# Token selection, attention and mixture of experts on one core: the second mean taken out of the weights, the opening loads and the expert biases laid elsewhere

## The chip, the cores and the metric

The kernel runs on one core of one Trainium2 chip. The metric is the device time of one execution in microseconds (us). The core has five engines that take their instructions in order and wait for each other through semaphores: TensorE (PE: matmuls and transposes into PSUM), VectorE (DVE), ScalarE (ACT), GpSimd (POOL) and SyncE (SP, which here only issues DMAs). PEld is TensorE's loading of weights.

## The reference, cut to what matters

```python
h = tok(x, w, b)           # scores = x.w + b; the 204 best of 256 rows per batch, times sigmoid(score)
h = h + attn(layernorm(h)) # one head, D = 64, softmax over 204 rows, with a row mask
h = h + ffn(layernorm(h))

def ffn(x):                # x: 32 batches x 204 rows x 64
    mu = mean(x); var = mean((x - mu)**2)
    xn = (x - mu) * rsqrt(var + EPS) * gamma + beta
    logits = xn @ Wr + br                       # 8 experts, the best two of each row, softmax of these
    for e in range(8):
        h = gelu(xn @ W1[e] + b1[e])            # 64 -> 128
        y = y + (h @ W2[e] + b2[e]) * w_full[..., e, None]   # 128 -> 64
```

The argument of `ffn` has just been through a layernorm, so two normalisations stand behind one another; the kernel does them as one, with the eps of both in its variance.

## The kernel before, in words

All work is float32. The 32 batches are cut into 8 units of 4 batches. A unit's rows lie across the free axis, features across the partitions: two batches share the 128 partitions (the `halves`, 64 each), and two pairs `pr` of them follow one another, so that a unit is a tile of 128 x 408 (`C` = 408, `S` = 204).

The first part of the kernel is a pipeline of 8 stages, s = 0 to 7, written out by hand, each engine with its own order of calls (PE from line 984, DVE from 1289, ACT from 698, POOL from 509, SP from 367). Stage s does for unit s: the selection by one-hot matmuls (`select_z`, L821, and `select`, L832), q and k (`project`, L856), v (`values`, L866), scores (L877) and their row maxima (`row_max`, L1160) and exponentials (`softmax`, L632). For the unit before it: the transposes of the exponentials (`turn_exp`, L889), the copies of them (`copy_ET`), `attend` (L900), `copy_OT` (L650), the denominators (`one_over_den`, `turn_den`), and on POOL `scale_out` and `residual` (L488), which leave the unit in the tile `H`. For the unit two stages back: `centre2` (L912), which multiplies `H` with `center` (identity less a mean over each block of 64), `squares2`, `variance2` (L917) and 1/std on POOL (L476). For the unit three stages back: `turn_std2`, a write of 1/std to HBM and a read of it spread over partitions (`rbc2`), and `normalise2` (L1186) on DVE, which multiplies the centred unit, still in PSUM, with `rbc2` into `uT`. DVE also compares the scores of the next unit (`compare`, L1123, `one_hot`, L1132) and has sums, gates and `statistics` (L1142) of the unit after that.

Ahead of stage 0 lies the opening: loads of x and of the tok weight, which SP broadcasts to all partitions as `w_bc` (L294, the first DMA of its queue) and ACT as `b_col` (L542); `statistics(0)`, then `weigh0`, `score_sum(0)` and `score_sum(1)` on DVE, and `weigh(1)` and `weigh(2)` (L432) ahead of `inverse_std(0)` and `normalise(0)` on POOL.

At the end of stage 1 PE works out what beta adds in the experts (`expert_bias`, L788: 8 matmuls of one column), in the router, and turns b1 and b2 (`prepare_ffn`, L791 to L793). ACT multiplies W1 with gamma (`prepare_ffn`, L577), DVE the router weight (`prepare_router`, L1192).

The second part, from line 1031, runs 64 steps k (unit, expert): `hidden` (L952), gelu (L673), `second` (L967), a weighting on DVE (L1264), a sum on POOL (L499). Into its steps the last units' `centre2`, `variance2` and routing are laid. 

## Time and profile before

| | |
|---|---|
| median of the runs shown (two: 241.26 and 284.97 us) | 263.12 us |
| the profiled execution's own time | 242.04 us |
| its span, first to last instruction | 240.2 us |
| mean granted TensorE clock | 0.986 |
| busy: PE, DVE, POOL, ACT | 91%, 69%, 62%, 59% |

The profile is of one execution, at 242.04 us. A row of a timeline merges instructions of one kind that follow one another: its start, how long it lasted, its engine, its line, and in brackets how long the engine stood idle before it and for whom it waited. A float32 matmul leaves two records.

### The profile page before, as it was taken

To read this page: it belongs to the slowest core of one execution; us is meant where nothing else is said; L and a number is where in the kernel's file an instruction comes from. 1 tells how busy PE (TensorE), PEld (TensorE's weight loads), DVE (VectorE), ACT (ScalarE), POOL (GpSimd) and SP (SyncE) were. 2 spreads that over 40 slices of the span, in tenths; PEclk is the share of its full clock that TensorE was granted. 3 is DMA by queue.
4 is the path that set the end of the run, shared out by engine and by line. 5 is a ranking of instruction groups with operands and counts; after the bars stand their busy time and mean duration, and the time that the engine had idled before them with its cause. 6 is when DMAs were issued, how large, how long until landed. Compare 5 with 4: busy or idle time off the path is not lost.

```text
span 240.2 us, 5179 instructions
## 1 busy us (share of the span) xinstructions
PE 219.0 (91%) x1610; PEld 123.9 (52%) x1610; DVE 166.1 (69%) x550; ACT 140.9 (59%) x343; POOL 148.7 (62%) x192
## 2 busy tenths in 40 slices
PE   0568799999999989999999999999999999999991
PEld 0346568676767757767534444354443534433420
DVE  4999989689998999765835463754657365483362
ACT  2523957676767657576675455555647556466630
POOL 2768576649896949540635984585655546556662
PEclk9999997999999999999999999999999999999997
DMA  4245650133323221112935806716575492855811
GB/s 113 45 134 162 106 156 14 61 111 93 110 61 103 77 85 36 39 29 61 221 71 144 193 0 155 163 40 175 112 196 131 119 239 61 188 112 130 178 27 35
DMA packets 18564, 25.72 MB, mean 107 GB/s; under 512 B 4970, under 2 KB 15594, under 8 KB 18538
## 3 DMA queue, kind: packets, MB, share of 16 engines
q10 hardware_dynamic: 6256, 13.50, 23.2%
q1 hardware_dynamic: 12282, 11.90, 19.0%
q8 instruction: 13, 0.21, 0.4%
q14 instruction: 13, 0.11, 0.2%
HBM read 23.43 MB, written 1.96 MB: 106 GB/s over the span
## 4 chain that ended last, share of the span: by engine, by line
PE 54%; DVE 4%; DMA 3%; issue 2%; ACT 2%; SPq 0%; ACTq 0%; DVEq 0%
PE PD L952 19%; PE PD L967 17%; DMA rbc<-rstd2d 3%; PE PD L900 2%; PE PD L928 2%; PE PD L977 2%; PE PD L889 2%; PE PD L912 1%; PE PD L877 1%; PE PD L917 1%; PE PD L935 1%; PE PD L821 1%; PE PD L832 1%; DVE ye L1264 1%; ACT E L632 1%
## 5 line engine op out<-in xcount | busy, mean ns | idle before, releaser
L1264 DVE SCALAR_TENSOR_TENSOR ye<-PD,b_col,mb 128x408 f32<-128x408 f32 x64 | 41.0, 641 | 48.9 <-PE PD L967 48.1
L499 POOL TENSOR_TENSOR acc<-acc,ye 128x408 f32<-128x408 f32 x52 | 54.6, 1049 | 30.8 <-DVE ye L1264 27.9
L673 ACT ACTIVATE hid<-PD,b_eff 128x816 f32<-128x816 f32 x64 | 56.6, 935 | 27.1 <-PE PD L952 23.1
L952 PE MATMUL PD<-uT,w_g 64*128 64x408 f32 x256 | 53.0, 530 | 0.4 <-ACT hid L673 0.4
L967 PE MATMUL PD<-hid,w_sb 128*64 128x408 f32 x256 | 51.1, 519 | 0.2 <-DVE ye L1264 0.2
L632 ACT ACTIVATE E<-PD,nmax 102x204 f32<-102x204 f32 x64 | 26.8, 436 | 15.5 <-DVE nmax L1160 15.5
L967 PEld LDWEIGHTS PD<-hid,w_sb 128*64 128x64 f32 x256 | 15.5, 136 | 32.0 <-issue 26.7
L952 PEld LDWEIGHTS PD<-uT,w_g 64*128 64x128 f32 x256 | 21.9, 186 | 19.3 <-ACT hid L673 6.1
L476 POOL TENSOR_TENSOR rstd<-veps,neg_half 102x8 f32<-102x8 f32 x8 | 13.1, 1639 | 20.8 <-DVE veps L1182 20.8
L1123 DVE SCALAR_TENSOR_TENSOR ahead<-srow,score,PD 128x256 bf16<-128x256 f32 x56 | 23.0, 476 | 0.0
L1160 DVE TENSOR_REDUCE nmax<-PD 102x2 f32<-102x408 f32 x32 | 17.1, 576 | 2.2 <-PE PD L877 1.2
L821 PE MATMUL PD<-pick,XZ 128*64 128x204 f32 x128 | 15.2, 387 | 2.2 <-POOL XZ L470 2.0
L877 PE MATMUL PD<-kT,qT 64*102 64x204 f32 x128 | 15.0, 352 | 2.0 <-DVE v L1151 1.6
L889 PE MATMUL PD<-ident,E 102*102 102x102 f32 x128 | 14.7, 260 | 1.8 <-ACT E L632 1.2
L499 POOL TENSOR_TENSOR acc<-H,ye 128x408 f32<-128x408 f32 x8 | 8.4, 1046 | 12.3 <-DVE ye L1264 12.3
L1132 DVE TENSOR_TENSOR pick<-row_no,PD 128x1632 f32<-128x1632 f32 (+1 forms) x9 | 15.0, 1666 | 0.7
L900 PE MATMUL PD<-ET,v 102*64 102x204 f32 x128 | 14.6, 349 | 0.0
L642 ACT ACTIVATE ET<-PD 102x816 f32<-102x816 f32 x15 | 12.9, 863 | 2.3 <-PE PD L889 2.2
L432 POOL TENSOR_TENSOR xw<-X,w_bc 128x512 f32<-128x512 f32 x7 | 9.2, 1314 | 7.7 <-DMA X<-in_x 7.7
L463 POOL TENSOR_TENSOR inv<-spread,neg_half 128x8 f32<-128x8 f32 x8 | 13.3, 1666 | 0.6
L889 PEld LDWEIGHTS PD<-ident,E 102*102 102x102 f32 x128 | 12.4, 136 | 2.3 <-ACT E L632 2.2
L632 ACT ACTIVATION_READ_ACCUMULATOR E<-PD,nmax 102x1 f32 x64 | 13.5, 211 | 0.0
(162 smaller groups left out, 344.8 us busy)
## 6 DMA issues: line engine op xcount, KB each, us to landing
mb<-mixd ACTq DMA_DIRECT2D x28, 408.0 KB, 5.7
srow<-scored SPq DMA_DIRECT2D x7, 512.0 KB, 4.4
rdbc<-rdend SPq DMA_DIRECT2D x16, 102.0 KB, 2.8
rbc<-rstd2d SPq DMA_DIRECT2D x16, 102.0 KB, 2.8
mb<-mixd SPq DMA_DIRECT2D x4, 408.0 KB, 6.5
X<-in_x ACTq DMA_DIRECT2D x6, 256.0 KB, 3.0
out<-y SPq DMA_DIRECT2D x7, 204.0 KB
w_raw<-in_L_ffn_W SPq DMA_DIRECT2D x2, 256.0 KB, 5.7
```

The lines of the kernel that those rows point to most:

```text
L499: pool.tensor_tensor(acc[n % 4][:, :], H[:, n, :] if e == 0 else acc[n % 4][:, :], ye[k % 4][:, :], ALU.add)\
L632: last = act.activation(E[pr][:, p, qt, :], S_ps[pr][:, p, qt * S:(qt + 1) * S], ACT.Exp, bias=nmax[pr][:, p * R + qt:p * R + qt + 1], sca ...
L673: act.activation(hid[k % 4][:, :, :], hid_ps[k % 2][:, :, 0:C], ACT.Gelu, bias=b1_eff[:, e:e + 1]).then_inc(hid_ok, 1)
L821: last = pe.matmul(z_ps[halves[p], cols(pr, 0, R)], XZ[u % 2][:, g, :], pick[u % 2][:, g, :], start=(t == 0), stop=(t == T - 1))
L877: last = pe.matmul(S_ps[pr][:, p, qt * S:(qt + 1) * S], qT[halves[p ^ pr], pr, qt * Q:(qt + 1) * Q], kT[halves[p ^ pr], pr, :], start=True ...
L889: last = pe.transpose(ET_ps[:, p, kt * S + qt * Q:kt * S + (qt + 1) * Q], E[pr][:, p, qt, kt * Q:(kt + 1) * Q], ident[0:Q, 0:Q])
L900: last = pe.matmul(OT_ps[halves[p], cols(pr, 0, R)], v[u % 2][:, pr, kt, p, 0:D], ET[pr][:, p, kt * S:(kt + 1) * S], start=(kt == 0), stop ...
L952: last = pe.matmul(hid_ps[k % 2][:, p, 0:C], w1_g[halves[p], e, :], uT[halves[p], n, :], start=True, stop=True)
L967: last = pe.matmul(y_ps[k % 2][halves[p], :], w2_sb[:, e, :], hid[k % 4][:, p, :], start=True, stop=True)
L1123: dve.scalar_tensor_tensor(out=ahead[:, g, :], in0=line, scalar=score[u % 3][:, g:g + 1], in1=order[:, (1 - t) * P:(1 - t) * P + N], op0=A ...
L1160: dve.tensor_reduce(nmax[pr][:, p * R:(p + 1) * R], S_ps[pr][:, p, :].rearrange("q (r s) -> q r s", r=R), AX.X, ALU.max, negate=True).then ...
L1264: dve.scalar_tensor_tensor(out=ye[k % 4][:, :], in0=y_ps[k % 2], scalar=b2_col[:, e:e + 1], in1=mb[n % MB][:, e, :], op0=ALU.add, op1=ALU. ...
```

## The change

1. The opening. `w_bc` and `b_col` are no longer broadcast by DMA. POOL issues two small DMAs (64 values and one) into `tok_col`, PE turns these into a PSUM tile by two transposes of a broadcast column, and DVE copies it to `wb_bc`. The load of x is now the first DMA on SP's queue. On DVE `statistics(0)` stands behind `score_sum(0)`, and `gate_value(0)` before `score_sum(1)`; on POOL `weigh(2)` stands behind `normalise(0)`.
2. The mean. `W1` times gamma is multiplied with `center` on PE (`centre_experts`, in stage 2: four quadrants of 64 x 64, twice 512 columns) and copied by ACT over `w1_raw` (`copy_centred`); the router weight likewise (`centre_router`, at the end of stage 1, behind a multiplication on DVE). `normalise2` then multiplies `H` itself, in SBUF, with `rbc2`. What `centre2` makes serves the variance alone, and so its PSUM bank comes free sooner: waits for `u_ok` become waits for `rstd2T_ok`, and `turn_den` loses one.
3. `centre2` of units 0 to 5 is four matmuls of 64 x 64 on 204 columns, each in its own quadrant of the array, in place of one of 128 x 128 on 408; units 6 and 7, in the second part, keep the one.
4. `expert_bias` is cut in four calls of two experts, between the matmuls of stage 1.
5. ACT copies `OT` between the exponentials of the two pairs, no longer within those of the second, and in stage 7 behind all; PE has `attend(6, 1)` behind `variance2`, and at the end `hidden(0)`, `turn_exp(7, 1)`, `logits(1)` where it had `logits(1)`, `turn_exp(7, 1)`, `hidden(0)`.

```diff
         @block.sync
-            sp.dma_start(w_bc[:, :], tok_w.partition_broadcast(P)).then_inc(wbc_in, 16)
             load_x0(sp, 0)
...
         @block.gpsimd
+            pool.dma_start(tok_col[:, 0:1], tok_w.unsqueeze(1)).then_inc(tok_in, 16)
+            pool.dma_start(tok_col[0:1, 1:2], tok_b.unsqueeze(1)).then_inc(tok_in, 16)
             pool.wait_ge(dve_prep, 1)
...
             weigh(1)
-            weigh(2)
             pool.wait_ge(dve_prep, 2)
             inverse_std(0)
             normalise(0)
+            weigh(2)
             apply_gate(0)
...
         @block.scalar
+            def copy_centred():
+                act.wait_ge(w1cp_ok, 1)
+                act.wait_ge(pe_prep, 3)
+                act.activation(w1_c[:, :, :].rearrange("p e h -> p (e h)"), w1c_ps.rearrange("p b c -> p (b c)"), ACT.Copy)\
+                    .then_inc(act_prep, 1)
...
                     copy_ET(u, 1)
+                if s == 2:
+                    copy_centred()
...
                 softmax(s, 0)
-                softmax(s, 1, [0])
-                if (u := unit(s, 1)) is not None:
+                if (u := unit(s, 1)) is not None and s < UNITS - 1:
                     copy_OT(u)
-                softmax(s, 1, [1])
+                softmax(s, 1)
+                if s == UNITS - 1:
+                    copy_OT(s - 1)
...
         @block.tensor
+            def centre_experts():
+                pe.wait_ge(w1g_ok, 1)
+                pe.wait_ge(exp_ok, 4)
+                pe.wait_ge(scoreT_ok, 4)
+                rows = w1_g[:, :, :].rearrange("p e h -> p (e h)")
+                for bank in range(2):
+                    for i, p in enumerate(halves):
+                        last = pe.matmul(w1c_ps[halves[i ^ bank], bank, :], center[p, p],
+                                         rows[p, bank * 512:(bank + 1) * 512], start=True, stop=True)
+                last.then_inc(w1cp_ok, 1)
+
+            def centre_router():
+                pe.wait_ge(wrg_ok, 1)
+                for p in halves:
+                    last = pe.matmul(wrc_ps[p, :], center[p, p], wr_g[p, :], start=True, stop=True)
+                last.then_inc(pe_prep, 1)
...
             def centre2(u):
                 pe.wait_ge(h1_ok, u + 1)
                 if u <= 1:
                     pe.wait_ge(dve_prep, 7)
+                    pe.wait_ge(wr_ok, 1)
                 else:
-                    pe.wait_ge(u_ok, u - 1 if u < UNITS - 2 else u)
-                if u + 1 < UNITS - 1:
-                    pe.wait_ge(rdenT_ok, u + 2)
-                pe.matmul(c2_ps[u], center[:, :], H[:, u, :], start=True, stop=True).then_inc(c2p_ok, 1)
+                    pe.wait_ge(rstd2T_ok, u - 1 if quad[u] else u)
+                if not quad[u]:
+                    pe.matmul(c2_ps[u].rearrange("p a c -> p (a c)"), center[:, :], H[:, u, :], start=True, stop=True).then_inc(c2p_ok, 1)
+                    return
+                pe.wait_ge(rdenT_ok, u + 2)
+                for pr in range(2):
+                    for p in range(2):
+                        last = pe.matmul(c2_ps[u][halves[p ^ pr], pr, :], center[halves[p], halves[p]],
+                                         H[halves[p], u, cols(pr, 0, R)], start=True, stop=True)
+                last.then_inc(c2p_ok, 1)
...
                 values(s)
+                if s == 1:
+                    expert_bias(0, 2)
                 scores(s, 0)
...
                     attend(u, 0)
+                if s == 1:
+                    expert_bias(2, 4)
                 scores(s, 1)
-                if (u := unit(s, 1)) is not None:
+                if s == 1:
+                    expert_bias(4, 6)
+                if (u := unit(s, 1)) is not None and s < UNITS - 1:
                     attend(u, 1)
+                if s == 1:
+                    expert_bias(6, NE)
+                    prepare_ffn()
+                    centre_router()
...
-                if s == 1:
-                    pe.wait_ge(rdenT_ok, 1)
-                    expert_bias(0, NE)
-                    prepare_ffn()
+                if s == UNITS - 1:
+                    attend(s - 1, 1)
                 turn_exp(s, 0)
 
+            hidden(0)
+            turn_exp(UNITS - 1, 1)
             logits(1)
-            turn_exp(UNITS - 1, 1)
-            hidden(0)
...
         @block.vector
             def normalise2(u):
                 dve.wait_ge(rb2_in, 32 * (u + 1))
-                dve.tensor_tensor(uT[:, u, :], c2_ps[u], rbc2[:, :], ALU.mult).then_inc(u_ok, 1)
+                dve.wait_ge(h1_ok, u + 1)
+                dve.tensor_tensor(uT[:, u, :], H[:, u, :], rbc2[:, :], ALU.mult).then_inc(u_ok, 1)
...
+                dve.tensor_scalar(wr_g[:, :], wr_raw[:, :], gamma_col[:, 0:1], None, ALU.mult).then_inc(wrg_ok, 1)
...
-            statistics(0)
+            dve.wait_ge(wbp_ok, 1)
+            dve.tensor_copy(wb_bc[:, :], wb_ps).then_inc(wb_ok, 1)
+            weigh0()
+            score_sum(0)
+            statistics(0)
...
                     statistics(u)
+                if s == 1:
+                    prepare_router()
```

On TensorE, the end of stage 1 before the change (E are the exponentials, OT and v attention, w_raw is W1, b_nat are b1 and b2):

```order
L877 MATMUL PD<-kT,qT 102x204 x4
L900 MATMUL PD<-ET,v 64x204 x4
L877 MATMUL PD<-kT,qT 102x204 x4
L900 MATMUL PD<-ET,v 64x204 x4
L788 MATMUL PD<-beta_col,w_raw 128x1 x8
L791 MATMUL PD<-wr_raw,beta_col 102x8
L792 MATMUL PD<-ident,b_nat 128x8
L793 MATMUL PD<-ident,b_nat 128x8
L889 MATMUL PD<-ident,E 102x102 x8
```

and the same place after it, from the same scores on:

```order
L909 MATMUL PD<-kT,qT 102x204 x4
L934 MATMUL PD<-ET,v 64x204 x4
L805 MATMUL PD<-beta_col,w_raw 128x1 x2
L909 MATMUL PD<-kT,qT 102x204 x4
L805 MATMUL PD<-beta_col,w_raw 128x1 x2
L934 MATMUL PD<-ET,v 64x204 x4
L805 MATMUL PD<-beta_col,w_raw 128x1 x2
L808 MATMUL PD<-wr_raw,beta_col 102x8
L809 MATMUL PD<-ident,b_nat 128x8
L810 MATMUL PD<-ident,b_nat 128x8
L826 MATMUL PD<-wr_g,center 64x8 x2
L921 MATMUL PD<-ident,E 102x102 x8
```

The one block of eight one-column matmuls has become four of two (the first stands ahead of these rows), and the centring of the router is new, between the small matmuls and the transposes of stage 1.

On VectorE, the boundary of stages 1 and 2, before:

```order
L1142 BN_STATS stat<-X 128x6 x8
L1197 COPY b_T<-PD 128x8
L1198 COPY b_col<-PD 128x8
L1200 TENSOR_TENSOR br_eff<-PD,br_bc 102x8
L1201 TENSOR_TENSOR b_eff<-PD,b_T 128x8
L1192 TENSOR_SCALAR wr_bd<-wr_raw,gamma_col 64x8 x2
L1167 RECIPROCAL rden<-den 102x8
```

and after (wr_g is the router weight times gamma, which TensorE's L826 waits for):

```order
L1198 BN_STATS stat<-X 128x6 x8
L1248 TENSOR_SCALAR wr_g<-wr_raw,gamma_col 128x8
L1258 COPY b_T<-PD 128x8
L1259 COPY b_col<-PD 128x8
L1261 TENSOR_TENSOR br_eff<-PD,br_bc 102x8
L1262 TENSOR_TENSOR b_eff<-PD,b_T 128x8
L1252 COPY wr_bd<-PD 64x8 x2
L1223 RECIPROCAL rden<-den 102x8
```

The multiplication with gamma has moved ahead of the copies, directly behind the statistics, and TensorE now waits for it.

On TensorE in stage 2, before and after (w_g is W1 times gamma; the last row of the first and the seventh of the second are `centre2`):

```order
L889 MATMUL PD<-ident,E 102x102 x8
L832 MATMUL PD<-pick,X 64x204 x8
L841 MATMUL PD<-ident,rden_qk 8x102
L856 MATMUL PD<-zT,wq_bd 64x204 x4
L856 MATMUL PD<-zT,wk_bd 64x204 x4
L912 MATMUL PD<-H,center 128x408
```

The same place in the changed kernel:

```order
L921 MATMUL PD<-ident,E 102x102 x8
L819 MATMUL PD<-w_g,center 64x512 x4
L866 MATMUL PD<-pick,X 64x204 x8
L873 MATMUL PD<-ident,rden_qk 8x102
L888 MATMUL PD<-zT,wq_bd 64x204 x4
L888 MATMUL PD<-zT,wk_bd 64x204 x4
L951 MATMUL PD<-H,center 64x204 x4
```

Four matmuls of 512 columns are added once, and the form of `centre2` changes here and in stages 3 to 7.

## Rows read from the trace of the kernel before

**Rows 1.** The page: span, busy time by engine, granted TensorE clock in 40 slices

```profile
span 240.2 us, 5179 instructions
...
PE 219.0 (91%) x1610; PEld 123.9 (52%) x1610; DVE 166.1 (69%) x550; ACT 140.9 (59%) x343; POOL 148.7 (62%) x192
...
PEclk9999997999999999999999999999999999999997
```

**Rows 2.** Windows: us; busy time of PE, PEld, DVE, ACT, POOL; clock; DMA; GB/s

```profile
54.30:66.30 12.00, 11.98 (x121) 8.45 (x117) 11.18 (x42) 8.57 (x28) 10.31 (x17) 1.00 0.33 101
...
122.50:229.00 106.50, 106.32 (x600) 46.38 (x598) 57.30 (x166) 61.94 (x91) 66.06 (x62) 1.00 0.56 133
```

**Rows 3.** Timeline of TensorE, stage 3: start us, us, engine, line, operation, shapes, records

```profile
57.18 0.57 PE L856 MATMUL PD<-zT,wq_bd 64*64 64x204 f32 x8
57.58 0.53 PE L856 MATMUL PD<-zT,wk_bd 64*64 64x204 f32 x8
58.12 0.92 PE L912 MATMUL PD<-H,center 128*128 128x408 f32 x2
58.88 1.06 PE L866 MATMUL PD<-wv_bd,zT 128*102 128x132 f32 x8
```

**Rows 4.** Timeline of TensorE, end of stage 1 and start of stage 2

```profile
36.42 1.94 PE L788 MATMUL PD<-beta_col,w_raw 64*128 64x1 f32 x16
...
38.70 1.54 PE L889 MATMUL PD<-ident,E 102*102 102x102 f32 x8
...
40.16 2.59 PE L821 MATMUL PD<-pick,XZ 128*64 128x204 f32 x16
...
42.80 0.86 PE L889 MATMUL PD<-ident,E 102*102 102x102 f32 x8
...
43.59 1.60 PE L832 MATMUL PD<-pick,X 128*64 128x204 f32 x16
```

**Rows 5.** Windows: the clock at the start of stage 2

```profile
39.00:40.00 1.00, 1.00 (x8) 0.90 (x6) 1.00 (x4) 0.59 (x1) 0.96 (x1) 0.50 0.00 0
```

**Rows 6.** Timeline of the opening

```profile
1.25 0.41 SPq L280 DMA_DIRECT2D X<-in_x  x1
...
5.67 1.11 DVE L1142 BATCH_NORM_STATS2 stat<-X 128x6 f32<-128x64 f32 x8 [2.03 <-DMA X<-in_x]
...
6.89 2.83 POOL L432 TENSOR_TENSOR xw<-X,w_bc 128x512 f32<-128x512 f32 x2 [4.06 <-DMA X<-in_x]
...
9.98 0.43 DVE L1123 SCALAR_TENSOR_TENSOR ahead<-PD,score,tie 128x256 bf16<-128x256 f32 x1
```

**Rows 7.** The DMA view: kilobytes, us from issue to landing

```profile
X<-in_x SPq DMA_DIRECT2D x1, 128.0 KB, 4.4
...
b_col<-in_L_tok_b ACTq DMA_DIRECT2D x1, 0.5 KB, 4.6
```

**Rows 8.** Timeline of VectorE and GpSimd, end of stage 1

```profile
35.70 1.07 DVE L1160 TENSOR_REDUCE nmax<-PD 102x2 f32<-102x408 f32 x2 [0.55 <-PE PD L877]
...
37.80 1.07 DVE L1142 BATCH_NORM_STATS2 stat<-X 128x6 f32<-128x64 f32 x8
...
39.04 1.05 POOL L488 TENSOR_TENSOR H<-H,attn 128x408 f32<-128x408 f32 x1
...
39.16 1.20 DVE L1192 TENSOR_SCALAR wr_bd<-wr_raw,gamma_col 64x8 f32<-64x8 f32 x2
```

**Rows 9.** Timeline: the second normalisation in stage 3, GpSimd beside it

```profile
61.34 1.04 POOL L441 TENSOR_TENSOR X<-X,gate 128x512 f32<-128x512 f32 x1
...
61.84 0.57 DVE L1186 TENSOR_TENSOR uT<-PD,rbc 128x408 f32<-128x408 f32 x1
```

**Rows 10.** Timeline: TensorE held by VectorE in stage 5

```profile
86.31 0.94 PE L877 MATMUL PD<-kT,qT 64*102 64x204 f32 x8 [0.91 <-DVE v L1151]
```

**Rows 11.** Timeline: start of the expert phase

```profile
115.71 0.88 PE L889 MATMUL PD<-ident,E 102*102 102x102 f32 x8 [0.54 <-DVE ET L1206]
...
121.57 0.96 PE L952 MATMUL PD<-uT,w_g 64*128 64x408 f32 x4 [0.37 <-ACT hid L673]
```

74 lines of the change are left out of this document (44 added, 30 removed).

## The prediction

> **What bounds the kernel now.** I read the page first. TensorE is busy 219.0 us of a span of 240.2 us, no other engine over 166.1, and its clock has one low slice beside the last [rows 1]. So I looked for the idle time of TensorE and for the low clock. The windows show that TensorE has no idle time in a middle stage (11.98 of 12.00 us) and almost none in the expert part (106.32 of 106.50 us). VectorE stands close behind it in the stage, at 11.18 of 12.00 us [rows 2]. Work taken from TensorE in a stage is therefore worth its full time, up to about 0.8 us a stage; then VectorE is the bound. In the expert part none of the change's edits removes work of TensorE.
>
> In the timeline of TensorE in stage 3, the centring of one unit holds the engine from 58.12 to 58.88, 0.76 us. The four matmuls of q just before, which are 64 x 64 on 204 columns in four quadrants, hold it from 57.18 to 57.58, 0.40 us [rows 3]. At the end of stage 1 the eight one-column matmuls run from 36.42. What follows them is slow: transposes of 1.54 us where the same eight transposes take 0.86 later, and a selection of 1.59 times its twin, 2.59 against 1.60 us [rows 4]. In that stretch the granted clock is 0.50, the lower of the two levels (1.2 GHz) [rows 5].
>
> **The change part by part,** against the profiled execution's 242.04 us (span 240.2 and 1.84 around it). The median of the two runs shown, 263.12, has one run far above the other; the profiled time lies beside the lower one, 241.26, and I predict on that scale.
>
> Opening. VectorE works without a stop from the landing of x at 5.67 to the first comparison at 9.98, 4.31 us [rows 6]. SP's half of x was issued at 1.25, behind one other DMA; with that gone it is issued about 0.47 us sooner and lands at about 5.2. The work behind it is the same, only in another order, so that the comparisons start at about 9.5: 0.5 us gained. The two sums of POOL, 2.83 us for both [rows 6], no longer both stand ahead of the inverse, which brings the normalised unit 1.4 us forward; but the picks come from VectorE and allow only part of that. The unknown is when the weight arrives. A DMA issued by POOL does not occur in this trace. The nearest rows are the small load of ACT, 4.6 us from issue to landing, and that of x, 4.4 [rows 7]. Two issues on POOL, then 4.6 us, two transposes and a copy would let the first product start at about 6.4, 0.7 us later than 5.67. Bounds: 1.4 gained (the whole of one POOL sum) to 0.7 lost. I take 0.5 gained, as the weights need not arrive before 5.2 if a transfer of 65 numbers is no slower than the one of ACT less the bandwidth that x took from it.
>
> Bias spread. The one-column matmuls stay, as many as before. If the clock stays high the slow stretch goes: 1.54 - 0.86 and 2.59 - 1.60, together 1.67 us [rows 4]. Bounds: 0 to 1.7 gained. I take 1.7, since under 0.5 us of bias now stands between matmul groups of 0.9 us.
>
> Wait for the router. New on TensorE's path. By their place two of the four bias calls, a little under 0.5 us each (1.94 us for eight experts, from 36.42 on [rows 4]), stand ahead of the second scores; part of one falls in a wait of TensorE for k. So those scores, and the row maxima that VectorE started at 35.70 when they came, move by 0.6 us. The statistics of 37.80 to 38.87 move to 39.5. The product for the router comes next, and GpSimd's residual ran from 39.04 to 40.09 [rows 8]; it follows the copy of OT and moves little. The old product at the same place, two instructions of 8 columns, lasted 1.20 us from 39.16 beside that residual, and ended as it did [rows 8]. I expect the new one to end near 40.2. TensorE has run out of other work by about 38.4: ahead of the transposes of 38.70 [rows 4] stands the same work as before in another order, less the 0.3 us of wait that a bias call fills. So it stands some 1.8 us, and the transposes of 38.70 start at 40.4: 1.7 us lost. Behind it in TensorE's queue is everything of stage 2. Bounds: 0 (the product is ready) to 2.5 lost. VectorE's own order behind it loses little: it waits 1.85 us for the values in stage 2 [rows 8].
>
> Centring of the experts: four matmuls of 512 columns in four quadrants. By the 0.40 us of q, times 512/204, 1.0 us lost on TensorE, once. Two of the router add 0.1. Bounds: 0.8 to 2.0 (if they run two by two). The copy by ACT (1024 columns, about 1.1 us) lies beside the selection on TensorE, 1.60 us [rows 4], and costs nothing; without that cover the copy of h would be 1.1 us late.
>
> Centring of the units: 0.76 - 0.40 = 0.36 us in each of stages 2 to 7; at 0.4 (the pause of a full-array matmul between quadrant ones goes too) six give 2.4 us gained. Bounds: 0 to 2.8. VectorE hides none of it as long as its stage is under 11.6 us, and it is at 11.2.
>
> Second normalisation from SBUF. Before, its first operand was in PSUM, and it ran 0.57 us beside a GpSimd instruction that had begun 0.5 us earlier, unhindered [rows 9]. Now both operands are in SBUF. The router product above, SBUF only, did wait for GpSimd. So in stages 3 and 4, where GpSimd is in its gating of 1.04 us, I expect a wait of 0.5 to 1.0 us on VectorE, behind which the row maxima of the second pair stand, and the exponentials behind them. VectorE's slack in the stage takes most. Bounds: 0.3 gained (a shorter read) to 3 lost. I take 0.3 lost. The Trainium skill (GPSIMD Engine Reference, Specifications) says that GpSimd's SBUF interfaces are shared with VectorE and contend with its instructions that have two SBUF inputs. That speaks against this edit; by it every meeting costs up to one GpSimd instruction, and the slower rival below is what it gives in full.
>
> Start of the expert part. `hidden(0)` now covers the 0.54 us that TensorE stood for the copy of ET [rows 11]. But `logits(1)` comes about 1.9 us later, and the tanh of its routing stands ahead of the second gelu on ACT, for which TensorE waited 0.37 us at 121.57 [rows 11]. Following the order through, that matmul starts at 121.85 in old time: 0.3 us lost. Bounds: 0.5 gained to 0.8 lost.
>
> ACT's new place for OT: the copy now waits for `attend` in stage 1, on ACT alone; from stage 3 it falls in step. I cost it at nothing: TensorE has transposes and a selection ahead of what waits for those exponentials; without that cover it would cost the wait of about 0.3 us.
>
> The waits for `u_ok` that go hide behind nothing now and were hardly waited for: 0.
>
> Sum: -0.5 - 1.7 + 1.7 + 1.0 + 0.1 - 2.4 + 0.3 + 0.3 = -1.2, so 240.8 us.
>
> **The rivals.**
>
> The clock falls all the same (sum 242.5 us). For it: the wait for the router makes an emptier stretch than before, 0.9 us of small matmuls, 1.8 us idle and 0.8 us of transposes, and the clock fell in the old order after 2.5 us of small ones. Against it: real matmuls now stand between the biases. It gives back the 1.7 us. The skill's page TensorE: Matmul & The Clock Gate (Part 1) says that the clock follows how busy the array has been; by that rule the idle wait counts against the change, and the time is this rival's.
>
> No wait for the router and an earlier opening (238.2 us). The product is ready when TensorE comes to it, which saves 1.7, and the opening gains 1.4 in place of 0.5. For it: nothing but small shifts decides whether the product meets the residual. Against it: VectorE ends its statistics at 39.5, a microsecond after TensorE is there, even with no meeting. The stall of 0.91 us in stage 5 [rows 10] may also go or stay with such shifts.
>
> VectorE becomes the bound through the port (243.8 us, slower than before). The second normalisation is held in each of stages 3 to 7 by a GpSimd instruction of 1.04 us, and GpSimd in turn by it. From 0.4 us of hold on, what VectorE loses in a stage is more than the slack left to it by the shorter centring; five stages at 1.0 less 0.4 make 3.0 us. For it: it was late already in stage 5, where TensorE waited 0.91 us for it [rows 10]. Against it: GpSimd is idle at that point in stages 5 to 7.
>
> The change doesn't do what it says (244.2 us): the quadrants run two by two. Then the units' centring gains nothing and the experts' costs 2.0. Against it are the 0.40 us of q [rows 3].
>
> **How the numbers follow.** Forecast 0.42, clock 0.26, early 0.17, port 0.10, quadrants 0.03, and 0.02 for what I don't see. The likeliest gives 240.8 us. The range reaches from the early rival's with a little of the stall in stage 5 gone, 237.6, to the port rival's, 243.8. A measurement of this kernel can tell about 2% from no change, which is 4.8 us here: faster than 237.2 needs the early rival and more (0.12), slower than 246.9 two of the losing rivals at once (0.04); the rest, 0.84, lies within.
>
> **What would show it.** Opening: the first product of VectorE at about 5.3 and the first comparison at 9.5. Clock: 1.00 from 36 to 44 us, and transposes of stage 1 at 0.86. Router: an idle time of 1 to 2 us of TensorE before the transposes, released by VectorE. Experts: four matmuls in 1.0 us. Centring: 0.40 us to the values. Port: `uT` longer than 0.6 us in stages 3 and 4. I am wrong if TensorE waits for VectorE or ACT in stages 3 to 7 for more than 1.5 us in all, or if the first product is later than 6.4.

## The result and the profile after

| | before | after |
|---|---|---|
| median, us | 242.75 (240.92 to 284.97, 10 runs) | 246.78 (244.81 to 247.47, 11 runs) |
| ratio, 95% interval | | 1.0162 (1.0120 to 1.0205) |
| profiled execution: time; span | 242.04; 240.2 | 247.05; 245.0 |
| mean granted TensorE clock | 0.986 | 0.982 |

The kernel became slower by 1.6%, and the upper end of the interval lies just past the 2% that tell a change from none. The forecast was 1.2 us faster, with 243.8 as the end of its range. The medians are of all runs and the ratios of the undisturbed ones alone, so that the single run of 284.97 us is in no ratio.

The page of the changed kernel, in answer to [rows 1]:

```profile
span 245.0 us, 5289 instructions
...
PE 223.3 (91%) x1660; PEld 125.4 (51%) x1660; DVE 166.1 (68%) x555; ACT 142.0 (58%) x344; POOL 151.7 (62%) x194
...
PEclk9999998599999999999999999999999999999998
```

TensorE is busy 4.3 us longer and the low stretch of its clock covers two slices, not one. So the span did not grow by idle time alone.

The opening, timeline of all engines, in answer to [rows 6]:

```profile
1.34 0.80 POOL L421 DMA_DIRECT2D tok_col<-in_L_tok_w  x1 [0.83 <-POOLq L1435]
...
2.13 0.56 POOL L422 DMA_DIRECT2D tok_col<-in_L_tok_b  x1
...
5.67 0.34 PE L1024 MATMUL PD<-ident,tok_col 64*128 64x64 f32 x1 [5.67 <-DMA tok_col<-in_L_tok_b]
...
6.24 0.23 DVE L1341 COPY wb_bc<-PD 128x65 f32<-128x65 f32 x1 [1.29 <-PE PD L1025]
...
6.55 1.26 POOL L440 TENSOR_TENSOR xw<-X,wb_bc 128x512 f32<-128x512 f32 x1 [2.44 <-DVE wb_bc L1341]
6.57 1.79 DVE L1138 TENSOR_TENSOR xw<-X,wb_bc 128x512 f32<-128x512 f32 x1
...
11.29 0.48 DVE L1179 SCALAR_TENSOR_TENSOR ahead<-PD,score,tie 128x256 bf16<-128x256 f32 x1
```

The weight is in place at 5.67, the product starts at 6.57, and the first comparison 1.31 us later than before. Both products start together, and VectorE's lasts 1.79 us beside GpSimd's of 1.26. The DMA view (kilobytes, us from issue to landing) says which load was late:

```profile
X<-in_x SPq DMA_DIRECT2D x1, 128.0 KB, 2.5
...
tok_col<-in_L_tok_w POOLq DMA_DIRECT2D x1, 0.2 KB, 3.5
```

SP's half of x, issued at 0.80, was there 2.5 us later (4.4 before), so the first place on the queue did bring x forward, by more than 2 us. But x was not what the start waited for.

TensorE: the first transposes (stage 0), then the end of stage 1 and the start of stage 2, in answer to [rows 4]:

```profile
28.36 0.91 PE L921 MATMUL PD<-ident,E 102*102 102x102 f32 x8 [1.49 <-ACT E L645]
...
42.93 0.38 PE L826 MATMUL PD<-wr_g,center 64*64 64x8 f32 x4 [2.00 <-DVE wr_g L1248]
...
43.24 1.60 PE L921 MATMUL PD<-ident,E 102*102 102x102 f32 x8
...
44.77 2.99 PE L855 MATMUL PD<-pick,XZ 128*64 128x204 f32 x16
...
47.86 1.16 PE L921 MATMUL PD<-ident,E 102*102 102x102 f32 x8
```

VectorE and GpSimd at the same place, in answer to [rows 8]:

```profile
40.96 1.07 DVE L1198 BATCH_NORM_STATS2 stat<-X 128x6 f32<-128x64 f32 x8
...
41.80 1.05 POOL L496 TENSOR_TENSOR H<-H,attn 128x408 f32<-128x408 f32 x1
...
41.95 0.93 DVE L1248 TENSOR_SCALAR wr_g<-wr_raw,gamma_col 128x8 f32<-128x8 f32 x1
```

TensorE stands 2.00 us for `wr_g`, which runs beside GpSimd's residual and ends with it. Then the transposes, the selection and the next transposes are all slow. A window over that stretch gives the granted clock (the first number behind the counts of POOL), which answers to [rows 5]; the second is of a middle stage, from one `select_z` to the next, as in [rows 2]:

```profile
41.00:47.80 6.80, 4.87 (x29) 3.38 (x30) 6.17 (x34) 3.09 (x8) 6.09 (x13) 0.55 0.00 1
...
59.15:70.88 11.73, 11.71 (x124) 8.30 (x124) 11.54 (x39) 8.25 (x28) 10.31 (x15) 1.00 0.38 104
```

TensorE in stage 3, in answer to [rows 3]:

```profile
63.38 0.57 PE L888 MATMUL PD<-zT,wq_bd 64*64 64x204 f32 x8
63.78 0.53 PE L888 MATMUL PD<-zT,wk_bd 64*64 64x204 f32 x8
64.32 0.57 PE L951 MATMUL PD<-H,center 64*64 64x204 f32 x8
64.82 1.15 PE L898 MATMUL PD<-wv_bd,zT 128*102 128x132 f32 x8
65.90 0.94 PE L909 MATMUL PD<-kT,qT 64*102 64x204 f32 x8
```

The centring holds the engine for 0.50 us (64.32 to 64.82) and the values for 1.08 (64.82 to 65.90). From the same timeline: the experts' centring in stage 2, a wait in stage 4 that answers to [rows 10], and the start of the expert part, to [rows 11]:

```profile
48.95 1.09 PE L819 MATMUL PD<-w_g,center 64*64 64x512 f32 x8
49.97 1.60 PE L866 MATMUL PD<-pick,X 128*64 128x204 f32 x16
...
79.91 0.94 PE L909 MATMUL PD<-kT,qT 64*102 64x204 f32 x8 [0.35 <-DVE v L1207]
...
118.29 0.91 PE L921 MATMUL PD<-ident,E 102*102 102x102 f32 x8
...
126.56 0.96 PE L994 MATMUL PD<-uT,w_raw 64*128 64x408 f32 x4 [0.91 <-ACT hid L686]
```

**Where the 4.8 us of span came from.** The starts of the same work in both timelines give it:

- to TensorE's first transposes, 25.77 before (a start from its timeline) and 28.36 after: +2.59, of which 1.31 was there at the first comparison and 1.28 came between the two (by chance and not by the change, as the pair of `before` and `b_spread` below shows);
- from these to the transposes of the end of stage 1 (38.70 [rows 4], 43.24): +1.95, the wait for the router and its centring less small gains;
- from there to `select` of stage 2 (43.59 [rows 4], 49.97): +1.84, of which 1.02 is the experts' centring and 0.8 a lower clock for longer;
- the six shorter centrings: -1.1 (below), and a stall of stage 5 gone that [rows 10] shows, less a new one of 0.35 in stage 4: -0.6;
- the start of the expert part (turn of the last unit +4.65, second gelu's successor 126.56 less 121.57, +4.99): +0.34; all else -0.2.

One sentence of the prediction names [rows 8] for VectorE's wait of 1.85 us for the values in stage 2. The row, of the kernel before, is this:

```profile
48.07 0.77 DVE L1151 TENSOR_TENSOR v<-PD,vbias 102x264 f32<-102x264 f32 x2 [1.85 <-PE PD L866]
```

### The profile page after: what moved, and what is told of

It is laid out like the page before. It is cut to its first block, busy times and chain, and to the rows that moved or that the text cites. A ratio compares the mean times of both kernels' runs of the same rounds, so it can differ in the third digit from the quotient of the medians.

```text
span 245.0 us, 5289 instructions
## 1 busy us (share of the span) xinstructions
PE 223.3 (91%) x1660; PEld 125.4 (51%) x1660; DVE 166.1 (68%) x555; ACT 142.0 (58%) x344; POOL 151.7 (62%) x194
## 4 chain that ended last, share of the span: by engine, by line
PE 62%; DVE 4%; issue 1%; ACT 0%; DVEq 0%; ACTq 0%
PE PD L994 20%; PE PD L1009 19%; PE PD L921 3%; PE PD L909 3%; PE PD L970 2%; PE PD L934 2%; PE PD L958 2%; PE PD L866 2%; PE PD L855 2%; PE PD L1019 2%; PE PD L977 1%; PE PD L898 1%; DVE ye L1325 1%; PE PD L888 1%; DVE ahead L1179 1%
## 5 line engine op out<-in xcount | busy, mean ns | idle before, releaser
L994 PE MATMUL PD<-uT,w_raw 64*128 64x408 f32 x256 | 53.0, 530 | 1.1 <-ACT hid L686 0.9
L994 PEld LDWEIGHTS PD<-uT,w_raw 64*128 64x128 f32 x256 | 21.8, 186 | 20.2 <-ACT hid L686 7.0
L855 PE MATMUL PD<-pick,XZ 128*64 128x204 f32 x128 | 15.7, 396 | 1.8 <-POOL XZ L478 1.8
L909 PE MATMUL PD<-kT,qT 64*102 64x204 f32 x128 | 16.3, 366 | 0.3 <-DVE v L1207 0.3
L440 POOL TENSOR_TENSOR xw<-X,wb_bc 128x512 f32<-128x512 f32 x7 | 9.2, 1317 | 9.0 <-DMA X<-in_x 6.6
```

The lines of the kernel that those rows point to most:

```text
L855: last = pe.matmul(z_ps[halves[p], cols(pr, 0, R)], XZ[u % 2][:, g, :], pick[u % 2][:, g, :], start=(t == 0), stop=(t == T - 1))
L909: last = pe.matmul(S_ps[pr][:, p, qt * S:(qt + 1) * S], qT[halves[p ^ pr], pr, qt * Q:(qt + 1) * Q], kT[halves[p ^ pr], pr, :], start=True ...
L994: last = pe.matmul(hid_ps[k % 2][:, p, 0:C], w1_c[halves[p], e, :], uT[halves[p], n, :], start=True, stop=True)
```

## The experiments

A label with `a_` is the changed kernel with an edit, one with `b_` the kernel before with one. Ratios are to the kernel before on the same chip, where its median was 242.69 us (`a_loads`, `a_router`, `a_full`, `b_spread`), 242.71 (`b_onebias`, `b_norm`, `a_opening`, `a_repair`), 241.95 (the four with wide biases) or 242.54 (`b_early`, `a_repair_early`). "High" counts the runs whose mean granted clock is 0.992 or more; of the 102 runs of the kernel before beside these variants four are. The last five columns are starts in the profiled execution: the first comparison of VectorE, and `select_z` of stages 0 to 3 on TensorE.

| kernel | median us (runs) | ratio (95%) | high | comp. | 0 | 1 | 2 | 3 |
|---|---|---|---|---|---|---|---|---|
| before | 242.75 (10) | | | 9.98 | 14.62 | 26.61 | 40.16 | 52.94 |
| after | 246.78 (11) | 1.016 (1.012-1.021) | 0 | 11.29 | 15.42 | 29.20 | 44.77 | 59.15 |
| a_loads | 245.12 (10) | 1.010 (1.005-1.015) | 0 | 10.23 | 14.34 | 26.92 | 42.50 | 56.71 |
| a_opening | 244.61 (10) | 1.008 (1.004-1.011) | 0 | 10.09 | 14.73 | 26.73 | 42.35 | 56.75 |
| a_router | 243.51 (10) | 1.003 (0.999-1.007) | 1 | 11.38 | 15.52 | 28.07 | 41.29 | 55.06 |
| a_full | 246.88 (4) | 1.020 (1.012-1.028) | 0 | 11.06 | 15.19 | 27.74 | 42.53 | 56.95 |
| a_repair | 243.71 (10) | 0.998 (0.992-1.004) | 2 | 10.16 | 14.80 | 28.48 | 41.43 | 55.46 |
| b_norm | 242.95 (10) | 1.001 (0.997-1.005) | 1 | 10.04 | 14.68 | 26.87 | 39.79 | 53.20 |
| b_spread | 241.63 (10) | 0.995 (0.990-1.000) | 2 | 9.98 | 14.62 | 28.51 | 41.02 | 54.43 |
| b_onebias | 238.72 (4) | 0.984 (0.980-0.989) | 4 | 9.99 | 14.64 | 26.64 | 38.00 | 50.66 |
| b_wide | 242.82 (12) | 1.001 (0.996-1.006) | 2 | 10.10 | 14.76 | 28.63 | 41.79 | 54.97 |
| a_wide | 244.73 (4) | 1.014 (1.007-1.021) | 0 | 11.19 | 15.32 | 27.86 | 42.82 | 56.88 |
| a_repair_wide | 241.37 (12) | 0.999 (0.996-1.003) | 10 | 10.05 | 14.70 | 26.68 | 39.45 | 52.66 |
| b_wide_busy | 243.11 (12) | 1.003 (0.998-1.009) | 2 | 10.47 | 15.10 | 27.85 | 43.12 | 56.10 |
| b_early | 240.59 (12) | 0.991 (0.987-0.995) | 7 | 10.02 | 14.68 | 26.66 | 38.64 | 51.41 |
| a_repair_early | 240.85 (12) | 0.993 (0.990-0.997) | 11 | 10.51 | 15.16 | 27.14 | 38.54 | 52.46 |

### The loads and the order of the opening

`a_loads` broadcasts the weight by DMA again, and leaves the new order of VectorE and GpSimd. `a_opening` undoes the order too.

```diff
 # a_loads; sync, scalar, gpsimd
+            sp.dma_start(wb_bc[:, 0:D], tok_w.partition_broadcast(P)).then_inc(tok_in, 16)
             load_x0(sp, 0)
+            act.dma_start(wb_bc[:, D:D + 1], tok_b.partition_broadcast(P)).then_inc(tok_in, 16)
-            pool.dma_start(tok_col[:, 0:1], tok_w.unsqueeze(1)).then_inc(tok_in, 16)
-            pool.dma_start(tok_col[0:1, 1:2], tok_b.unsqueeze(1)).then_inc(tok_in, 16)
 # a_opening also: vector, and weigh(2) on gpsimd back behind weigh(1)
+            statistics(0)
             weigh0()
             score_sum(0)
-            statistics(0)
-            gate_value(0)
             score_sum(1)
+            gate_value(0)
```

> The changed kernel with the tok weight and bias broadcast by SP and ACT again, and nothing else undone. Theory (late weight: the small loads of POOL land at 5.67 and the first product waits for them, then is held by GpSimd's sum, and all this comes back 2.6 us later at TensorE's first transposes of exponentials, 28.36 against 25.77): the first comparison back near 9.9, these transposes near 25.8, and about 2.6 us less than the changed kernel, 244.2. Rival (the new order of VectorE and GpSimd is what costs): the comparison stays near 11 and the time within 0.7 us of 246.8.

> The changed kernel with loads and order of the opening both as before. Theory (loads cost 1.1 us and the order 0.25, as the first comparison stands at 9.98, 10.23 without the new loads, and 11.29 with both): first comparison at 9.98, 1.3 us less than the changed kernel, 245.5. Rival (the 2.6 us by which TensorE's first transposes came later all belong to the opening): 244.2 or less.

VectorE in `a_loads`, timeline:

```profile
5.99 0.69 DVE L1135 TENSOR_TENSOR xw<-X,wb_bc 128x512 f32<-128x512 f32 x1 [2.33 <-DMA wb_bc<-in_L_tok_b]
...
7.44 0.78 DVE L1151 TENSOR_TENSOR score<-ssum,wb_bc 128x8 f32<-128x8 f32 x1
...
10.23 0.48 DVE L1176 SCALAR_TENSOR_TENSOR ahead<-PD,score,tie 128x256 bf16<-128x256 f32 x1
```

The product lasts 0.69 us where it was 1.79, since it starts 0.95 us ahead of GpSimd's, and the comparison comes 1.06 us sooner. The median fell by 1.66 us and that of `a_opening` by 2.17: the opening lost time, by two causes. The weight came 0.58 us later than by the broadcast (6.57 against 5.99), and the hold on the product cost 1.1. These two make 1.68; 0.61 of it is lost again, as now the addition of the bias (7.44) meets GpSimd's product and lasts 0.78 us where it was 0.17. The order alone gained nothing that shows: 10.23 with it, 10.09 without. The 2.6 us that I expected of `a_loads` were too many: 1.28 of them are the chance in stage 0 that is described below.

### The wait for the router

`a_router` keeps everything and puts VectorE's multiplication between its two row maxima of stage 1.

```diff
                 row_max(s, 0)
+                if s == 1:
+                    prepare_router()
...
-                if s == 1:
-                    prepare_router()
```

> The changed kernel with VectorE's product for the router between the row maxima of the two pairs of stage 1, where VectorE waited 1.06 us anyway. Theory (TensorE's wait of 2.00 us for the product costs its length and brings the low clock on): no wait ahead of the router's centring, the clock stays at 1.00 in stage 2, and 2.0 + 2.4 us less than the changed kernel, 242.4. Rival 1 (the one-column and other small matmuls alone bring the clock down): the wait goes, the clock is low all the same, 2.0 us less, 244.8. Rival 2 (VectorE has to wait there for GpSimd and the wait only moves): within 0.7 us of 246.8.

Timelines of VectorE and of TensorE, here in two fences:

```profile
36.59 0.22 DVE L1248 TENSOR_SCALAR wr_g<-wr_raw,gamma_col 128x8 f32<-128x8 f32 x1
```

```profile
39.74 0.28 PE L826 MATMUL PD<-wr_g,center 64*64 64x8 f32 x4
39.95 1.41 PE L921 MATMUL PD<-ident,E 102*102 102x102 f32 x8
```

Away from the residual the multiplication lasts 0.22 us, and TensorE does not wait for it. The median fell by 3.27 us, more than the 2.00 of the wait (1.13 of the rest lies ahead of it, 28.07 against 29.20 in the table, and is not the edit's). The clock is low behind it all the same (a selection of 2.73 us), so it does not take the wait to lower it: the theory fell, and of my rivals the first held. Whether the wait would do it alone no run shows.

### Centring in quadrants, and the second normalisation

`a_full` does all units' `centre2` by one full matmul, as before, with its waits. `b_norm` is the kernel before with one edit: its second normalisation reads `H` from SBUF, which leaves the second mean out.

```diff
 # a_full
-        quad = [u < UNITS - 2 for u in range(UNITS)]
+        quad = [False for u in range(UNITS)]
...
+                if u < UNITS - 2:
+                    pe.wait_ge(rdenT_ok, u + 2)
                 if not quad[u]:
 # b_norm
-                dve.tensor_tensor(uT[:, u, :], c2_ps[u], rbc2[:, :], ALU.mult).then_inc(u_ok, 1)
+                dve.tensor_tensor(uT[:, u, :], H[:, u, :], rbc2[:, :], ALU.mult).then_inc(u_ok, 1)
```

> The changed kernel with the centring of all units as one matmul of 128 x 128 on 408 columns. Theory (the quadrants save what the distance from one stage's selection to the next shows, 11.91 against 11.73 us, 0.18 us a stage, since the values that follow take longer): 1.1 us more than the changed kernel, 247.9. Rival (the 0.4 us a stage of my forecast): 2.4 us more, 249.2.

> The kernel before with the second normalisation reading the uncentred unit from SBUF; the weights are not centred, so the second mean is left out of the output. Theory (the port costs little, as VectorE's slack takes it): the instruction longer than 0.6 us where GpSimd works beside it, time within 0.5 us of before. Rival (VectorE becomes the bound): 1.04 us in each of stages 3 to 7, time 2 to 3 us over before.

TensorE in stage 3 of `a_full`, timeline:

```profile
62.12 0.92 PE L948 MATMUL PD<-H,center 128*128 128x408 f32 x2
62.88 1.06 PE L898 MATMUL PD<-wv_bd,zT 128*102 128x132 f32 x8
63.87 0.94 PE L909 MATMUL PD<-kT,qT 64*102 64x204 f32 x8
```

Centring and values together hold TensorE for 1.75 us (62.12 to 63.87); in quadrants 1.58 (64.32 to 65.90). The stage is 11.90 us long (56.95 to 68.85) against 11.73. That is 0.17 to 0.18 us a stage, 1.1 in six. The medians do not tell it: 246.88 against 246.78.

The VectorE group of the second normalisation in `b_norm` (duration in ns, lowest, median, highest):

```profile
L1186 DVE TENSOR_TENSOR uT<-H,rbc x8: 573/640/1172, 62.1 to 176.7; 128x408 f32<-128x408 f32 x8
```

With the first operand in PSUM the highest of the eight was 582 ns. So it is held by GpSimd, by 0.6 us at worst, and the median does not move beyond its interval of 0.4% either way: the port rival's mechanism exists and cost nothing that shows. The hold can also fall on GpSimd: in stage 4 of `b_norm` VectorE's instruction takes its 0.57 us and GpSimd's gating beside it 1.77 us for 1.04. The Trainium skill (GPSIMD Engine Reference, section Specifications) says that GpSimd's SBUF interfaces are shared with VectorE, and that VectorE's instructions with two SBUF inputs contend with it. The trace agrees: 1.79 us for 0.69 in the opening, and here. The router's multiplication, 0.93 us for 0.22, has one full input and a column of scalars, and was held as well.

### The biases and the clock

`b_spread` is the kernel before with its eight biases in four calls, where the change has them. `b_onebias` has one matmul of 8 columns in place of eight of one, and so leaves out the biases of seven experts.

```diff
 # b_spread: expert_bias(0, 2) behind values, (2, 4) and (4, 6) around the second scores, (6, NE) at the end
 # b_onebias
-                for e in range(e0, e1):
-                    pe.matmul(w1b_ps[:, e:e + 1], w1_raw[0:D, e, :], beta_col[:, :], start=True, stop=True)
+                pe.matmul(w1b_ps[:, 0:NE], w1_raw[0:D, 0, :], beta_col[:, 0:1].to_broadcast([D, NE]), start=True, stop=True)
```

> The kernel before with the expert biases cut in four calls of two experts between the matmuls of stage 1, and nothing else. Theory (spreading keeps the clock up when nothing stands behind the small matmuls): clock 1.00 from 36 to 44 us, 1.7 us less than before, 241.1 on the scale of 242.75. Rival (the clock falls all the same, as the other small matmuls and transposes follow in one block): within 0.5 us of before.

> The kernel before with one matmul of eight columns, the first expert's bias, in place of the eight one-column matmuls; the biases of seven experts from beta are left out, so the output is not the reference's. Theory (the small matmuls bring the clock down, wherever they stand): clock 1.00 from 36 to 44 us, and 1.6 us of matmuls and 1.7 us of low clock less, 239.4 on the scale of 242.7. Rival (the low clock of stage 2 has another cause, and the small matmuls only happen to stand ahead of it): a slow selection in stage 2 again, 1.6 us less, 241.1.

TensorE in `b_spread`, and then in `b_onebias`, timelines:

```profile
39.25 0.60 PE L789 MATMUL PD<-beta_col,w_raw 64*128 64x1 f32 x4
...
40.18 0.91 PE L890 MATMUL PD<-ident,E 102*102 102x102 f32 x8
41.02 2.24 PE L822 MATMUL PD<-pick,XZ 128*64 128x204 f32 x12
```

```profile
36.45 0.38 PE L787 MATMUL PD<-beta_col,w_raw 64*128 64x8 f32 x2
...
37.16 0.91 PE L888 MATMUL PD<-ident,E 102*102 102x102 f32 x8
38.00 1.60 PE L820 MATMUL PD<-pick,XZ 128*64 128x204 f32 x16
```

In the profiled execution of `b_spread` the clock falls in the selection, with no block and no wait ahead of it. That execution, 245.52 us, is the longest of its ten; two others, 239.47 and 239.51 us, had a mean clock of 0.993 and more. The median of 241.63, a ratio of 0.995 (0.990 to 1.000), leaves open whether the spread gains. In `b_onebias` it does not fall, `select_z` of stage 2 starts 2.16 us sooner, and the median is 3.99 us under that of before. So removing seven of the eight small matmuls is worth their time, 1.54 us (37.16 against 38.70), and the 1.67 of the clock on top; the rest of the 3.99 is not assigned.

`b_spread` shows a second thing. Up to stage 1 it is the kernel before, and both start their first selection at 14.62. The values of stage 0, of the kernel before and then of `b_spread`:

```profile
19.09 1.15 PE L866 MATMUL PD<-wv_bd,zT 128*102 128x132 f32 x8
```

```profile
19.78 2.09 PE L867 MATMUL PD<-wv_bd,zT 128*102 128x132 f32 x8
```

All matmuls of `b_spread` are long like this one up to about 23.4, those of the kernel before only up to 18.2, and the first transposes start at 27.67, not 25.77. The changed kernel has the same late rise: from the first comparison to the first transposes it takes 17.07 us, where `a_router`, the same program up to stage 1, takes 15.85 and the kernel before 15.79. That it is the clock is concluded from the lengths, as a selection of 2.99 to 3.06 us in stage 0 is as long as that of stage 2 at a granted clock of 0.50; the clock line itself reads 9 in these slices in both pages.

My next theory was that the single column, as too little work, brings the clock down. `b_wide` makes each bias matmul 64 columns wide, in 2.00 us for the eight; `a_wide` does so in the changed kernel, `a_repair_wide` with the three repairs below. `b_wide_busy` adds 26 matmuls of 128 columns, of no use, to the opening.

```diff
 # all four
-                    pe.matmul(w1b_ps[:, e:e + 1], w1_raw[0:D, e, :], beta_col[:, :], start=True, stop=True)
+                    pe.matmul(PD[3][:, 1, 2 * D + e:2 * D + e + 64], w1_raw[0:D, e, :], beta_col[:, 0:1].to_broadcast([D, 64]),
+                              start=True, stop=True)
 # b_wide_busy
+            keep_busy(20)
             spread_score0()
             turn_score(1)
             prepare_attn()
+            keep_busy(6)
```

> The kernel before with each one-column bias matmul made 64 columns wide (the column of beta repeated; the columns that are too many are overwritten by the next expert or the next matmul). Nothing is left out. Theory (it is how little the array does in these 1.8 us that brings the clock down in stage 2, not how many instructions they are): clock 1.00 from 36 to 44 us, the block as long as before as the weight loads set it, 1.7 us less than before and the spread of its runs narrower, 241.0. Rival (the count of small matmuls or the 1.8 us themselves bring it down): a slow selection again, within 0.5 us of before.

> The changed kernel with the same wide bias matmuls, its wait of 2.0 us for the router's product untouched. Theory (the wait alone is enough to bring the clock down): slow transposes and selection in stage 2 again, within 0.7 us of the changed kernel's 246.8. Rival (the small matmuls were needed for it): clock 1.00, 2.4 us less, 244.4.

> The changed kernel with the opening as before, the router's product early, the old order at the start of the expert part, and the wide bias matmuls. Theory: clock 1.00 in stage 2, 1.7 to 2.4 us less than the same without the wide matmuls, 241.5; beside the wide form of the kernel before it is 0.2 us slower, for the centring of experts and router costs 1.2 and that of the units gives 1.0. Rival (the centring in quadrants pays once the clock is out of it): at least 1 us under the wide form of the kernel before.

> The kernel before with the wide bias matmuls and 26 matmuls without a use on TensorE in the opening, 20 ahead of the first scores and 6 ahead of the first selection. Theory (TensorE starts the first selection at the low clock, 2.99 us where 1.60 is usual, because it had done little, and what it does beforehand raises it): selection of stage 0 at 1.6 us, and 0.5 to 1.5 us less than without them, as VectorE holds the stage in part. Rival (VectorE holds all of stage 0): the selection is short and the time the same; or they delay the scores, and it is longer.

Timeline of `b_wide`:

```profile
38.44 2.00 PE L788 MATMUL PD<-beta_col,w_raw 64*128 64x64 f32 x16
...
40.71 1.15 PE L890 MATMUL PD<-ident,E 102*102 102x102 f32 x8
```

The clock falls again (its selection lasts 2.99 us), in `a_wide` too. So width alone does not hold it. The median of `a_wide`, 244.73, is 2.05 us under that of the changed kernel all the same; in its profiled execution 1.24 of this is the early rise in stage 0.

`a_repair_wide` is another matter. Its biases are wide, in four calls, and the wait for the router is gone: here the clock stays high in stage 2 of the profiled execution, and 10 of its 12 runs have a mean clock of 0.992 or more. With narrow biases in four calls these are 2 of 10 (`a_repair`, `b_spread`), with wide ones in a block 2 of 12 (`b_wide`), with wide ones in four calls but the wait kept none of 4 (`a_wide`). That is what my theory for `a_repair_wide` said, and so was its median, 241.37 for 241.5. But against the kernel before nothing shows: 241.95 beside it, a ratio of 0.999.

In `b_wide_busy` the selection of stage 0 takes 1.86 us where it was 2.99, so the useless matmuls raise the clock; but they end at 10.00, in the way of the score's spreading at 9.83, and the first comparison comes 0.49 us later. TensorE then stands 1.86 us for `v`, as VectorE holds stage 0. And the clock falls in stage 1 instead:

```profile
27.85 2.99 PE L822 MATMUL PD<-pick,XZ 128*64 128x204 f32 x16
```

Nothing is gained. The Trainium skill (TensorE: Matmul & The Clock Gate, Part 1) says that the default is the throttled clock and that activity releases it. The opening of `b_wide_busy` agrees. The end of stage 1 does not follow from it: TensorE does no less in `b_wide` than in `b_onebias`, and in the profiled executions the clock falls in the first alone.

### Away with the block from the end of stage 1

`b_early` is the kernel before with W1 loaded sooner and the biases laid into waits of TensorE in stage 0, three ahead of the second scores, five behind. `a_repair_early` does so in the changed kernel, with three repairs (the opening undone, the router early, `hidden(0)` last again). `a_repair` is the repairs alone.

```diff
 # b_early; sync, then tensor
             read_scores(1)
+            for p in halves:
+                sp.dma_start(w1_raw[p, :, :], W1.rearrange("e d h -> d e h")).then_inc(w1_in, 16)
...
                     select(s, 1)
+                    expert_bias(0, 3)
...
                 scores(s, 1)
+                if s == 0:
+                    expert_bias(3, NE)
...
-                    expert_bias(0, NE)
                     prepare_ffn()
```

> The changed kernel with the opening as before, the router's product early, and the old order at the start of the expert part. Theory (each cost was found: 1.3, 2.0 and 0.3 us, and the centring of experts and units about cancel, 1.1 against 1.0): 3.6 us less than the changed kernel, 243.1, which is the kernel before within 0.7 us. Rival (a further cost is hidden in the rest, or the early product also frees the clock): 244.5 or more, or 241.5 or less.

> The kernel before with W1 loaded right behind the first spread scores and the eight expert biases in stage 0, three ahead of the second scores and five behind them, where TensorE stood 0.64 and 1.25 us. Nothing is left out. Theory (what brings the clock down in stage 2 is the stretch in which TensorE does little at the end of stage 1, 2.3 us with the biases in it; with 0.5 us of it left, as in the kernel with one bias, it stays up): clock 1.00 in stage 2, time near that kernel's, 238.7, and runs close together. Rival 1 (W1's load delays the spread scores or the biases wait for it): a wait of TensorE in stage 0 of over 1 us, 241 or more. Rival 2 (the low clock of stage 2 comes by chance): slow again in some runs, which lie 2 us apart or more.

> The same two moves in the changed kernel with its opening, router's product and expert start repaired. Theory (the two centrings cancel but for 0.2 us): 0.0 to 0.5 us over the other, 239.0. Rival (the low clock takes hold at the wait for the copy of centred experts or in the added matmuls): 241 or more.

TensorE in `b_early`, timeline:

```profile
24.69 1.17 PE L788 MATMUL PD<-beta_col,w_raw 64*128 64x1 f32 x10
25.82 0.91 PE L889 MATMUL PD<-ident,E 102*102 102x102 f32 x8
...
37.33 0.91 PE L889 MATMUL PD<-ident,E 102*102 102x102 f32 x8
38.64 1.60 PE L821 MATMUL PD<-pick,XZ 128*64 128x204 f32 x16 [0.41 <-ACT OT L650]
...
41.24 0.88 PE L889 MATMUL PD<-ident,E 102*102 102x102 f32 x8 [0.80 <-ACT ET L642]
```

The biases fill the wait that stood ahead of the transposes of 25.77 and delay them by 0.05 us; the transposes of stage 1 come 1.37 us sooner and at full clock. Behind them ACT is now late, by 0.41 and 0.80 us. The ratio to the kernel before is 0.991 and its interval excludes 1, though it is under the 2% that tell a change from none; 238.7 was expected and 240.59 came, since rival 2 held in part: the runs lie 4.25 us apart. It and `a_repair_early` are the fastest kernels here that leave nothing out.

`a_repair` alone, at 0.998 (0.992 to 1.004), gives back what the change had lost and no more. The parts do not add up in the medians: `a_opening` and `a_router` alone lie 2.17 and 3.27 us under the changed kernel, `a_repair` with both only 3.07. Its runs reach from 239.97 to 245.88, and its profiled execution has the late rise in stage 0 and the low clock in stage 2, so medians of ten runs size no part to a microsecond; the timelines do.

`a_repair_early` is level with `b_early`, so that what is left of the change about cancels: 1.1 us gained by the units' centring, 1.0 + 0.3 paid for the experts' and the router's.

**What the clock is worth, within one program.** Of `b_early`'s 12 runs the seven with a mean granted clock of 0.992 or more have a median of 239.38 us, the five of 0.988 or less one of 242.21. The instructions are the same. The mean clocks of the two groups, 0.993 and 0.987, on a span of 237.5 us account for some 1.4 us of the 2.8 (an estimate from these numbers); the rest is open. Nor does the mean clock fix the time: beside `b_wide` the kernel before has runs of 240.85 and of 243.12 us, both at 0.989. The kernel before has no run above 0.989 among the 23 beside `b_early`, but three of 29 beside `b_wide` are at 0.995 and 0.996, at 239.43 to 240.29 us.

## Why the prediction was wrong

**Bound: right.** TensorE bounds the stages; each place where it lost time shows in the end with at most small change.

**Opening: wrong in sign, +1.3 for -0.5.** The weight was in use at 6.57, not at the 5.2 I needed (and 0.17 later than the 6.4 of my own estimate, which was sound). I had both numbers and took the hopeful one. I also moved GpSimd's product to the same start as VectorE's, both waiting for the same copy, and did not look for the port there, though I weighed it for the second normalisation. `a_loads` shows the hold: 1.1 us on the product. And I moved x's landing by the 0.47 us of its issue alone, where it came more than 2 us sooner; that gave nothing, as the weight came later still.

**Clock: the step that failed most.** "If the clock stays high" was taken as 1.7 gained; nothing was gained, the clock rival (0.26) came true, and the stretch even cost 0.8 more: transposes 1.60 for 1.54, selection 2.99 for 2.59, and the next transposes 1.16 for 0.86. `b_spread` shows that cutting the block in four doesn't by itself hold the clock, `a_router` that it falls without the wait too, `b_wide` that width alone isn't it. So the rival was right in the outcome; that the idle wait did it, as it argued, is not shown. Of the 2.59 us up to the first transposes, 1.28 are the late rise in stage 0, for which I had no term. That is bad luck of the profiled execution and no effect of the change. The Trainium skill (TensorE: Matmul & The Clock Gate, Part 1) says that the point of transition varies by about 0.5 us either way between runs. It does vary here, but by more: `before` and `b_spread`, alike up to there, rise some 5 us apart, at about 18.2 and 23.4, and the measurement decides.

**Router wait: right,** 2.00 us of idle time for 1.8. With the router's centring (0.31 us, from 42.93 to 43.24) it made 1.95 on the path for 1.7 + 0.1. So was its mechanism: the multiplication meets the residual and ends with it.

**Experts: right,** 1.02 us for 1.0.

**Units' centring: right in mechanism, wrong in size, 1.1 us for 2.4.** I took q's 0.40 us from [rows 3] for a set of four quadrants. But in the same rows k's set takes 0.54, from 57.58 to 58.12, and the centring stands behind k, not behind q. It took 0.50, and the values behind it 0.09 more than before. `a_full` confirms 0.17 a stage.

**Port: right that it costs little, wrong in where it holds.** I expected a hold of 0.5 to 1.0 us in stages 3 and 4. The normalisation took 0.68 and 0.57 us there, in stages 5 to 7 its usual 0.57; GpSimd's gating beside it took 1.65 and 1.68 us for 1.04 in stages 5 and 6. The longest, 0.97 us, came in the expert part. 0.3 was taken and nothing measurable lost (`b_norm`). **Start of the expert part: right,** 0.34 for 0.3, though undone only together with other edits. **ACT's place for OT: not tested alone;** no wait of TensorE for it appears in the profile after.

**The stall of stage 5** went, as the early rival had left possible: 0.6 us gained, net.

With the opening at +1.3, the clock rival's terms and the centring at its real size, my own sum gives 242.04 + 1.3 + 1.7 + 1.1 - 1.1 + 0.3 + 0.3 = 245.6. The rest is 2.1 us of clock, 0.15 of the router and -0.6 from the stall, and the port's 0.3 was not paid; together 247.0 for the 247.05 of the profiled execution. As 1.28 of this is chance, the change's own part in that execution is about 3.7 us. Each losing term had its bound in the text; the range did not add them, since I let it reach to one rival at a time.

**What stays open.** What decides whether the clock falls at the end of stage 1. It stayed high in the profiled executions of the kernels with the biases gone or moved, and in that of `a_repair_wide`, where they stand there, cut in four calls and widened. The counts of runs at a high mean clock say the same: 4 of 4 and 7 and 11 of 12 with the biases gone or moved, 10 of 12 in `a_repair_wide`, at most 2 in every other. So the spread, the width and the missing wait may each be needed; that was not tested one by one, and not all counts are from one chip. The slower runs of `b_early` say that the clock falls in some executions even there. It is in part chance, and one profile of each kernel can't say how large a part.

## What to carry to other kernels

Two engines that wait for the same semaphore start together: look there for the port, before asking what each costs alone. Take the price of a small group of matmuls from the group in the same place of the sequence, from its start to that of the next, and count what the next one takes longer. A few microseconds of small matmuls that cannot shrink belong into a wait that stands there anyway; cutting them in pieces between real work gained nothing here that is clear of the noise. Before a difference of two profiled executions is given to an edit, compare them up to the first instruction that the edit touches: here a quarter of it, 1.28 of 5.0 us, was chance.

## What was not expected of the hardware

- Two transfers of 64 and 1 numbers, issued by GpSimd, held its issue for 0.80 and 0.56 us and took 3.5 and 3.4 us to land. The Trainium skill (DMA: Bandwidth & Descriptors, Anatomy of one DMA) gives this path a fixed cost of about 2.0 us; by it, as an estimate, the second of the two, issued at 2.13, would have been there at about 4.1. The measurement, 5.67, decides. The broadcasts that they replaced were no quicker to land (3.5 and 4.6 us in the profile before) but were issued sooner, at 0.78 and 1.30.
- A float32 matmul of one column costs as much as one of 64: 1.94 and 2.00 us for eight, 0.24 us each.
- The runs of one program (`b_early`) with a high and with a lower mean clock have medians 2.8 us (1.2%) apart. An effect under 1% needs runs enough for both.
- A late rise of the clock in stage 0 does not show in the granted clock of the profile, only in the length of the matmuls.
